# An expert stage in rounds of four pairs and nine singles, with the second half of the first rows loaded later

## The chip, the cores and the metric

The kernel runs on one core of a Trainium2 chip. The metric is the device time of one execution in microseconds (us); three runs of the kernel before are given, and one profiled execution with its trace. Engines: TensorE (PE, its weight loads PEld), VectorE (DVE), ScalarE (ACT), GpSimd (POOL) and SyncE (SP). A "q" behind a name is the engine's sequencer.

## The reference, cut to what matters

A decoder layer over 2048 tokens (4 x 512) of width 256: self-attention, an attention flow with a context, and a mixture of 160 experts, each followed by a layer norm. Each token goes to its 8 best experts; an expert is two small matrices.

```python
probs = jax.nn.sigmoid(x @ router_w.T + expert_bias[None, :])
top_w, top_idx = jax.lax.top_k(probs, 8)
top_w = top_w / (jnp.sum(top_w, axis=-1, keepdims=True) + 1e-09) * 2.5
combine = jnp.zeros((T, 160)).at[jnp.arange(T)[:, None], top_idx].set(top_w)
h1 = silu(jnp.einsum('th,eih->eti', x, w_gate))        # inner width 128
routed = jnp.einsum('eti,ehi->th', h1 * combine.T[:, :, None], w_down)
```

## The kernel before, in words

The program is four blocks one after the other, each closed by a barrier of all engines: `attend`, `mix` (context flow, router, placing of rows), `experts`, `combine`. The change lies in `experts` and in the end of `mix`.

**Pages.** In `mix` GpSimd writes each token's row (256 numbers, and the weights, codes and names of its eight experts) by indirect DMA into `row_pool`, sorted by expert in pages of 128 rows. An expert with one page left over is a *single*, two pages of one expert are a *pair*. VectorE works out the list of pairs and singles on the chip (`list_entries`), and `fill_tables` writes it into two tables: `tables.entry` (numbers of experts and of pages, read by SyncE into registers) and `tables.expert` (the names, read by VectorE). Places in the list that no expert fills name the shared expert, and their rows have destinations out of bounds, so that nothing is written for them; they are loaded, computed and sent like the others.

**Entries, halves, rounds.** An *entry* is a pair or a single: one load of weights (256 KB) and one load of rows (140 KB) for each page. A *half* is seven entries in the order single, pair, single, single, pair, single, single: two pairs and five singles, nine pages. A *round* is two halves, 14 entries and 18 pages; the buffers for weights (`e_w`) and rows (`X`) hold one round. The number of rounds is 1 + 2 x `more`, where `more` is worked out on the chip from the numbers of pairs and singles; a loop of 16 turns holds two rounds a turn and skips the turns from `more` on.

**An entry's way.** `step(at)` of each engine does, for entry n: TensorE transposes the rows (L1492), computes the gate of entry n-1 (L1503) and the down product of n-2 (L1512). VectorE copies the transposed rows to `e_xt` (L1549). ScalarE applies silu (L1563) and scales the product by the weights to `e_y` (L1570). GpSimd sends each page of n-2 to `contributions` by indirect DMA (L1583). All intermediate buffers have two places, chosen by the entry's parity.

**The pick.** At the first three entries of a half VectorE also works out weights and destinations of all nine pages of the half (L1525 to L1541). The first part waits until the rows of the whole half have landed, the third until the sends of the round before from this half have landed. ScalarE's first scaling of a half waits for it.

**SyncE's queue.** SyncE issues all loads in the order of the entries. At a half's first entry it reads 16 numbers into registers (L1389). Then for each entry: wait until the same slot's entry of the round before is transposed (at a half's first entry also until its half was picked, L1469), load the rows (L1403), wait until that entry's down product is done (L1473), load the weights (L1397). The first round's loads are issued at the end of `mix`: all weights when the tables are full, then a wait for the last dispatch (L729), then all 18 row loads; `experts` begins behind the barrier that follows (L627).

Of the kernel before, what the change touches and what calls it, by code (L numbers as in the profile page):

```python
# [53 lines left out]
PAIRS, ONES = 2, 5  # L54
ENTRIES = PAIRS + ONES
SLOTS = 2 * PAIRS + ONES
PAIRED = (False, True, False, False, True, False, False)
LISTED = 16
PAGES = EXPERTS + UNITS
HALVES = 2  # L60
RING_E = HALVES * ENTRIES
PAGES_E = HALVES * SLOTS
BODIES = 33
COLUMN = tuple(sum(PAIRED[:j]) if PAIRED[j] else PAIRS + j - sum(PAIRED[:j]) for j in range(ENTRIES))
PLACE_OF = tuple(2 * c if c < PAIRS else PAIRS + c for c in COLUMN)
# [447 lines left out]
class Order:  # L513
# [6 lines left out]
    def do(self, ins):  # L520
        self.n += 1
        ins.then_inc(self.sem, 1)
# [95 lines left out]
def mix(nc, inputs, x, ctx_t, ctx_r, od, rows, place, dispatch, last_sent, tables, w, pool, pool_filled, spent):  # L618
# [8 lines left out]
    with ExitStack() as ctx:  # L627
# [72 lines left out]
        def _(sp):  # L700
# [20 lines left out]
            listed = [tables.half(h) for h in range(HALVES)]  # L721
            for h in range(HALVES):
                for j in range(ENTRIES):
                    tables.load_weights(sp, w, h * ENTRIES + j, listed[h][0][COLUMN[j]])

# [4 lines left out]
            for h in range(HALVES):  # L730
                for j in range(ENTRIES):
                    tables.load_rows(sp, pool, h * ENTRIES + j, listed[h][1])

# [299 lines left out]
        def _(dve):  # L1033
# [32 lines left out]
            def step(n, part_b, part_c, part_a):  # L1066
# [116 lines left out]
                def list_entries():  # L1183
# [71 lines left out]
                    do(nc.vector.tensor_scalar(last_i[:, 0:1], pairs_to[:, EXPERTS - 1:], float(PAIRS * HALVES - 1), None, ALU.add))  # L1255
                    do(nc.vector.tensor_scalar(last_i[:, 1:2], odds_to[:, EXPERTS - 1:], float(ONES * HALVES - 1), 205.0,
# [3 lines left out]
                    do(nc.vector.tensor_scalar(last_i[:, 1:2], last_i[:, 1:2], 11, None, ALU.arith_shift_right))  # L1260
# [5 lines left out]
                def fill_tables():  # L1266
                    dve.wait_ge(tables_spread, 1)
                    halves = EXPERTS // ONES
                    in_pairs = lambda i: ps[:, 2, i * P:(i + 1) * P].rearrange("p (h a) -> p h a", a=PAIRS)
                    alone = lambda i: ps[:, 3, i * P:i * P + EXPERTS].rearrange("p (h a) -> p h a", a=ONES)  # L1270
                    both = tables.entry[:, 0:P // PAIRS, ENTRIES:ENTRIES + 2 * PAIRS].rearrange("p h (a k) -> p h a k", k=2)
                    do(nc.vector.tensor_copy(tables.entry[:, 0:P // PAIRS, 0:PAIRS], in_pairs(0)))
                    do(nc.vector.tensor_copy(tables.entry[:, 0:halves, PAIRS:ENTRIES], alone(0)))
                    for i in range(2):
                        do(nc.vector.tensor_copy(both[:, :, :, i], in_pairs(1 + i)))
                    do(nc.vector.tensor_copy(tables.entry[:, 0:halves, ENTRIES + 2 * PAIRS:], alone(2)))
                    names = tables.expert[:, 0:P // PAIRS, 0:2 * PAIRS].rearrange("p h (a k) -> p h a k", k=2)
                    for i in range(2):
                        do(nc.vector.tensor_scalar(names[:, :, :, i], in_pairs(0), -1.0, float(EXPERTS), ALU.mult, ALU.add))
                    do(nc.vector.tensor_scalar(tables.expert[:, 0:halves, 2 * PAIRS:], alone(0), -1.0, float(EXPERTS),  # L1280
                                               ALU.mult, ALU.add))
                    sync()
# [91 lines left out]
class Tables:  # L1374
# [3 lines left out]
    def __init__(self, nc, ctx, X):  # L1378
        self.nc, self.X = nc, X
        sb = lambda n, s, d: ctx.enter_context(nc.sbuf_tensor(n, s, d))  # L1380
        self.entry = sb("t_entry", [P, BODIES * HALVES, LISTED], I32)
        self.expert = sb("t_expert", [P, BODIES * HALVES, SLOTS], I32)
# [4 lines left out]
    def half(self, h):  # L1387

        listed = self.nc.values_load_multi_w_load_instructions(  # L1389
            self.entry[0:1, bass.ds(h, 1)].rearrange("a h e -> a (h e)"), engines=[mybir.EngineType.SP], min_val=0,  # L1390
# [3 lines left out]
        return [expert(e) for e in listed[:ENTRIES]], listed[ENTRIES:]  # L1394
# [4 lines left out]
    def load_rows(self, sp, pool, slot, pages):  # L1399
        j = slot % ENTRIES  # L1400
        for k in range(1 + PAIRED[j]):
            column = PLACE_OF[j] + k
            sp.dma_start(self.X[:, slot // ENTRIES * SLOTS + column],  # L1403
                         pool[bass.ds(pages[column] * P, P)]).then_inc(self.x_in[slot], 16)


def experts(nc, tokens, tables, w, pool, contrib):
# [5 lines left out]
    ORDERED = 5  # L1413
    pages_of = [1 + pair for pair in PAIRED]
    pages_before = [sum(pages_of[:j]) for j in range(ENTRIES)]
    at_half = lambda at: at.i * HALVES + at.k // ENTRIES
    at_entry = lambda at: at.slot % ENTRIES
    pages = lambda at: pages_of[at_entry(at)]
    page = lambda at: at.slot // ENTRIES * SLOTS + PLACE_OF[at_entry(at)]
    pages_done = lambda at: at.i * PAGES_E + at.k // ENTRIES * SLOTS + pages_before[at_entry(at)]  # L1420
    half = lambda at: at.slot // ENTRIES
    ALL = BODIES * RING_E
    with ExitStack() as ctx:
# [6 lines left out]
        same, chosen_w, chosen_d = (sb(f"e_{n}", [P, SLOTS, TOP_K]) for n in ("same", "chosen_w", "chosen_d"))  # L1430
        slot = sb("e_slot", [P, SLOTS])
        XT, G = sb("e_xt", [P, 2, DC * 2 * P]), sb("e_g", [P, 2, 2 * P])
        psX, psG, psY = (ctx.enter_context(nc.psum_tensor(f"e_ps{n}", [P, 2, S], F32)) for n in "xgy")
# [21 lines left out]
        def _(sp):  # L1455
            listed = {}

            def step(at):
                h, j = half(at), at_entry(at)
                if at.first(RING_E):  # L1460
                    return
                if j == 0:
                    listed[h] = tables.half(at_half(at))
                v = listed[h][0][COLUMN[j]]
# [5 lines left out]
                tables.load_rows(sp, pool, at.slot, listed[h][1])  # L1470
# [6 lines left out]
            for h in range(HALVES):  # L1477
                sp.wait_ge(sent[h], more * (16 * SLOTS) + 16 * SLOTS)
# [4 lines left out]
        def _(pe):  # L1483
            def step(at):
                if at.within(ALL):
                    pe.wait_ge(x_in[at.slot], 16 * pages(at) * at.uses())
                    if not at.first(2):
                        pe.wait_ge(xt_done, at.n - 1)
                    n = pages(at)
                    for c in range(DC):  # L1490
                        for k in range(n):
                            last = nc.tensor.transpose(psX[:, at.k % 2, (c * n + k) * P:(c * n + k + 1) * P],  # L1492
                                                       X[:, page(at) + k, c * P:(c + 1) * P], ident)
                    last.then_inc(turned, 1)
                f = at.back(1)
                if f.within(ALL):
                    pe.wait_ge(w_in[f.slot], 16 * f.uses())
                    pe.wait_ge(xt_done, at.n)
                    if not f.first(2):
                        pe.wait_ge(silu_done, at.n - 2)  # L1500
                    n = pages(f) * P
                    for c in range(DC):
                        last = nc.tensor.matmul(psG[:, f.k % 2, 0:n], W[:, f.slot, c * INTER:(c + 1) * INTER],  # L1503
                                                XT[:, f.k % 2, c * n:(c + 1) * n], start=c == 0, stop=c == DC - 1)
                    last.then_inc(gated, 1)
                f = at.back(2)
                if f.within(ALL):
                    pe.wait_ge(silu_done, at.n - 1)
                    if not f.first(2):
                        pe.wait_ge(y_done, pages_done(at.back(3)))  # L1510
                    for k in range(pages(f)):
                        last = nc.tensor.matmul(psY[:, f.k % 2, k * D:(k + 1) * D], G[:, f.k % 2, k * P:(k + 1) * P],  # L1512
                                                W[:, f.slot, DC * INTER:], start=True, stop=True)
                    last.then_inc(downed, 1)
            run(pe, step, 2)
# [255 lines left out]
```

## Time and profile before

| | us |
|---|---|
| three runs, median (lowest to highest) | 963.47 (961.55 to 964.27) |
| the profiled execution, its own time | 961.62 |
| its span | 959.80 |
| dispatch of rows by GpSimd ends, in the span | 579.9 |
| first transposes of the experts' stage | 592.3 |
| last send of GpSimd ends | 899.2 |
| first matrix product of `combine` | 904.7 |

Over the whole span TensorE is busy 83%, VectorE 53%, ScalarE 45%, GpSimd 40%, and the DMA engines move 227 GB/s. The page's second part shows the span in 40 slices; the experts' stage is the slices 25 to 37, where TensorE has nines and eights, GpSimd sevens, and the DMA engines nines. How to read it: shares over the span mix stages with different limits, so the rows below are taken from the experts' stage and from its two ends alone; an idle time is put down to what ended it, and "issue" is a time for which the profile shows nothing that was waited for.

### The profile page before, as it was taken

The numbers are of one execution on the slowest core, as the hardware profiler recorded it, in microseconds if no ns is written. First come the engines' busy times: TensorE is split into PE (matmuls) and PEld (weight loads), VectorE is DVE, ScalarE is ACT, GpSimd is POOL, SyncE is SP. The second block draws the span as 40 slices with busy tenths as digits, with TensorE's granted clock in tenths as the row PEclk, the third lists the DMA queues.
The fourth block names the chain that finished last, engine by engine and source line by source line (L and its number), as shares of the span: only waits on it lengthen the run. The fifth ranks groups of instructions, "written<-read, shape, count | busy, mean of one in ns | idle before, by whom it ended". The sixth has DMA issues, their size and how long they took to land. (4 is left out here: it accounts for less than half of the span.)

```text
span 959.8 us, 16403 instructions
## 1 busy us (share of the span) xinstructions
PE 800.7 (83%) x4010; PEld 533.0 (56%) x4010; DVE 506.0 (53%) x1284; ACT 431.2 (45%) x914; POOL 382.5 (40%) x380
## 2 busy tenths in 40 slices
PE   8999999999976888989798013998989998898495
PEld 4443333334324574748465012887878887776384
DVE  2688787787604247585755931443434333333076
ACT  2257776777762434251612000655555555555011
POOL 9000000000000000376667771777777777777300
PEclk9999999999996997999989655999999999999698
DMA  6998876887551110333222265999999999995594
GB/s 246 324 317 287 287 264 237 288 279 236 208 208 44 44 45 23 113 125 113 90 102 102 96 237 177 326 324 319 320 331 320 343 313 331 331 338 201 197 424 188
DMA packets 114624, 218.32 MB, mean 227 GB/s; under 512 B 28759, under 2 KB 61057, under 8 KB 108304
## 3 DMA queue, kind: packets, MB, share of 16 engines
q1 hardware_dynamic: 95088, 180.44, 55.6%
q0 software_dynamic: 17376, 35.20, 9.9%
q10 hardware_dynamic: 2112, 2.10, 0.6%
q8 instruction: 22, 0.36, 0.2%
q14 instruction: 26, 0.21, 0.1%
HBM read 128.63 MB, written 102.89 MB: 241 GB/s over the span
## 5 line engine op out<-in xcount | busy, mean ns | idle before, releaser
L1583 POOL DMA_INDIRECT contributions<-e_y,e_dest x234 | 228.4, 976 | 90.9 <-issue 53.0
L1709 POOL DMA_INDIRECT row_pool<-rows,places x128 | 131.5, 1028 | 159.9 <-issue 136.0
L1549 DVE COPY e_xt<-e_psx 128x256 f32<-128x256 f32 (+1 forms) x182 | 91.1, 500 | 162.2 <-PE e_psx L1492 151.4
L500 DVE TENSOR_REDUCE a_mx<-a_psS 128x2 f32<-128x1024 f32 x128 | 152.0, 1218 | 32.3 <-PE a_psS L323 32.1
L1503 PE MATMUL e_psg<-e_xt,e_w 128*128 128x128 f32 (+1 forms) x728 | 140.5, 317 | 30.6 <-DVE e_xt L1549 24.1
L458 ACT ACTIVATE a_e<-a_psT 128x512 f32<-128x512 f32 x256 | 137.9, 596 | 53.8 <-PE a_psT L353 50.0
L1512 PE MATMUL e_psy<-e_w,e_g 128*128 128x256 f32 x468 | 134.7, 389 | 0.0
L1563 ACT ACTIVATE e_g<-e_psg 128x128 f32<-128x128 f32 (+1 forms) x182 | 56.1, 308 | 167.4 <-PE e_psg L1503 162.9
L1503 PEld LDWEIGHTS e_psg<-e_xt,e_w 128*128 128x128 f32 x728 | 107.9, 198 | 38.6 <-DVE e_xt L1549 28.4
L1570 ACT ACTIVATE e_y<-e_psy,e_weight 128x256 f32<-128x256 f32 x234 | 105.3, 473 | 49.9 <-PE e_psy L1512 40.8
L1492 PE MATMUL e_psx<-m_c,rows 128*128 128x128 f32 x468 | 83.0, 279 | 35.1 <-PEq L627 35.1
L737 POOL MEMSET m_ones<- 128x128 bf16 (+2 forms) x3 | 0.5, 219 | 264.9 <-POOLq L147 264.9
L353 PE MATMUL a_psT<-a_q,a_k 128*128 128x512 f32 x256 | 98.6, 456 | 3.7 <-ACT a_e L458 1.8
L1492 PEld LDWEIGHTS e_psx<-m_c,rows 128*128 128x128 f32 x468 | 64.2, 144 | 54.3 <-issue 36.3
L1512 PEld LDWEIGHTS e_psy<-e_w,e_g 128*128 128x128 f32 x468 | 81.3, 196 | 6.4 <-issue 0.4
L353 PEld LDWEIGHTS a_psT<-a_q,a_k 128*128 128x128 f32 x256 | 41.2, 187 | 78.3 <-ACT a_e L458 42.1
L364 PE MATMUL a_psO<-a_e,a_v 128*32 128x512 f32 x512 | 68.2, 605 | 0.0
L323 PE MATMUL a_psS<-a_k,a_q 64*128 64x512 f32 x256 | 64.1, 497 | 0.0
L323 PEld LDWEIGHTS a_psS<-a_k,a_q 64*128 64x128 f32 x256 | 23.8, 183 | 43.2 <-issue 26.9
L859 PE MATMUL m_ps<-m_ct,m_et 128*128 128x512 f32 x64 | 35.0, 698 | 6.2 <-ACT m_et L964 6.2
L891 PE MATMUL m_ps<-m_at,m_cr 128*128 128x512 f32 x64 | 37.7, 745 | 2.7 <-ACT m_at L989 2.7
L1647 PE MATMUL c_ps<-c_c,m_c 128*128 128x256 f32 x160 | 38.9, 392 | 0.1
(258 smaller groups left out, 934.6 us busy)
## 6 DMA issues: line engine op xcount, KB each, us to landing
e_w<-w SPq DMA_DIRECT2D x182, 256.0 KB
row_pool<-fill SPq DMA_DIRECT2D x32, 1260.0 KB, 7.2
rows<-row_pool SPq DMA_DIRECT2D x234, 140.0 KB
c_c<-contributions SPq DMA_DIRECT2D x16, 1024.0 KB, 15.3
a_k<-k_parts SPq DMA_DIRECT2D x64, 128.0 KB, 3.5
a_q<-q_parts SPq DMA_DIRECT2D x32, 128.0 KB, 4.1
a_q<-q_parts SPq DMA_DIRECT2D x64, 64.0 KB, 3.5
contributions<-e_y,e_dest POOLq DMA_INDIRECT x234
```

Source lines behind the costliest of these rows:

```text
L323: last = nc.tensor.matmul(psS[:, pair, 1 - u], Q[main(u), at.slot, hh, qt * P:(qt + 1) * P], K[main(u), at.slot, hh], start=True, stop=True)
L353: nc.tensor.matmul(psT[:, BANK[k]], K[:, at.slot, hh, kt * P:(kt + 1) * P], Q[:, at.slot, hh], start=True, stop=True).then_inc(rescored, 1)
L364: last = nc.tensor.matmul(psO[rows], V[:, at.n // NG, kt, head * 2 * DH:(head + 1) * 2 * DH], E[:, kt * HG + hh], start=kt == 0, stop=kt = ...
L458: nc.scalar.activation(E[:, i], psT[:, BANK[i]], ACT.Exp, scale=DH ** -0.5).then_inc(expd, 1)
L500: nc.vector.tensor_reduce(mx[:, at.slot, qt, 2 * DH * pair::HALF], psS[:, pair], AX, ALU.max).then_inc(maxed, 1)
L1492: last = nc.tensor.transpose(psX[:, at.k % 2, (c * n + k) * P:(c * n + k + 1) * P], X[:, page(at) + k, c * P:(c + 1) * P], ident)
L1503: last = nc.tensor.matmul(psG[:, f.k % 2, 0:n], W[:, f.slot, c * INTER:(c + 1) * INTER], XT[:, f.k % 2, c * n:(c + 1) * n], start=c == 0, ...
L1512: last = nc.tensor.matmul(psY[:, f.k % 2, k * D:(k + 1) * D], G[:, f.k % 2, k * P:(k + 1) * P], W[:, f.slot, DC * INTER:], start=True, sto ...
L1549: nc.vector.tensor_copy(XT[:, at.k % 2, 0:n], psX[:, at.k % 2, 0:n]).then_inc(xt_done, 1)
L1570: nc.scalar.activation(Y[:, page(f) + k], psY[:, f.k % 2, k * D:(k + 1) * D], ACT.Copy, scale=weight[:, page(f) + k:page(f) + k + 1]).then ...
L1583: nc.gpsimd.indirect_dma_start(out=contrib, out_offset=bass.IndirectOffsetOnAxis(ap=dest[:, page(f) + k:page(f) + k + 1], axis=0), in_=Y[: ...
L1709: nc.gpsimd.indirect_dma_start(out=pool, out_offset=bass.IndirectOffsetOnAxis(ap=place[:, b, t, k:k + 1], axis=0), in_=rows[:, b, t], in_o ...
```

## The change: what it does

- A round becomes 13 entries with four pairs and nine singles, 17 pages (`PAIRS, ONES = 4, 9`). The halves are unequal: entries 0 to 6 (nine pages) and 7 to 12 (eight pages). The tables have one line for a round instead of one for a half; pairs come first in it, then singles, then the page numbers. `more` is worked out with the new numbers; a turn of the loop holds two rounds, as before.
- SyncE reads one round's line of 30 numbers at slot 0 (`tables.body`), instead of 16 numbers for each half.
- The end of `mix` loads the weights of 13 entries and the rows of entries 0 to 6 alone. SyncE's part of `experts` begins with reading line 0 again and loading the rows of entries 7 to 12, without a wait; then the rounds follow as before.
- TensorE computes the gate of entry n-2 and the down product of n-4 at step n (`GATE_LAG`, `DOWN_LAG`); ScalarE and GpSimd follow, and four steps instead of two drain the pipeline behind the loop. `e_psx` gets four banks, `e_psg` and `e_psy` keep two; `e_xt` and `e_g` get seven places. Places go by the slot, and as 13 is no multiple of them, `before` works out for each slot how many entries back its place was last used.
- The pick is done at the second, third and fourth entry of a half.
- `fill_tables` has eleven instructions instead of eight, of 0.3 us each.

```diff
-PAIRS, ONES = 2, 5
-PAIRED = (False, True, False, False, True, False, False)
+PAIRS, ONES = 4, 9
+PAIRED = (False, True, False, False, True, False, False, False, True, False, False, True, False)
+RING_E = PAIRS + ONES
+PAGES_E = 2 * PAIRS + ONES
+ENTRIES_OF = (range(0, 7), range(7, RING_E))
+PAGES_OF = (slice(0, 9), slice(9, PAGES_E))
+LISTED = RING_E + PAGES_E
...
-            for h in range(HALVES):
-                for j in range(ENTRIES):
-                    tables.load_rows(sp, pool, h * ENTRIES + j, listed[h][1])
+            for j in ENTRIES_OF[0]:
+                tables.load_rows(sp, pool, j, listed[1])
...
-                    do(nc.vector.tensor_scalar(last_i[:, 0:1], pairs_to[:, EXPERTS - 1:], float(PAIRS * HALVES - 1), None, ALU.add))
-                    do(nc.vector.tensor_scalar(last_i[:, 1:2], odds_to[:, EXPERTS - 1:], float(ONES * HALVES - 1), 205.0,
+                    do(nc.vector.tensor_scalar(last_i[:, 0:1], pairs_to[:, EXPERTS - 1:], float(PAIRS - 1), None, ALU.add))
+                    do(nc.vector.tensor_scalar(last_i[:, 1:2], odds_to[:, EXPERTS - 1:], float(ONES - 1), 57.0,
...
+    GATE_LAG, DOWN_LAG = 2, 4
+    def before(banks):
+
+        bank = lambda j: j % RING_E % banks
+        return [next(d for d in range(1, RING_E + 1) if bank(j - d) == bank(j)) for j in range(RING_E)]
+    XT_RING = 7
+    X_BANKS, G_BANKS, Y_BANKS = 4, 2, 2
+    x_back, g_back, y_back, xt_back = (before(n) for n in (X_BANKS, G_BANKS, Y_BANKS, XT_RING))
...
                 h, j = half(at), at_entry(at)
+                if at.slot == 0:
+                    listed[0] = tables.body(body(at))
                 if at.first(RING_E):
+                    if h > 0:
+                        tables.load_rows(sp, pool, at.slot, listed[0][1])
                     return
-                if j == 0:
-                    listed[h] = tables.half(at_half(at))
...
-                    if not at.first(2):
-                        pe.wait_ge(xt_done, at.n - 1)
+                    if not at.first(x_back[at.slot]):
+                        pe.wait_ge(xt_done, at.n - (x_back[at.slot] - 1))
...
-                f = at.back(1)
+                f = at.back(GATE_LAG)
...
-                f = at.back(2)
+                f = at.back(DOWN_LAG)
...
-                if at_entry(at) < 3:
-                    pick(at, at_entry(at))
+                if 1 <= at_entry(at) < 4:
+                    pick(at, at_entry(at) - 1)
```

## Rows read from the trace of the kernel before

**Rows 1.** Windows, one stretch: busy us (instructions) by engine, PE clock, DMA share, GB/s
```profile
700.00:750.00 50.00, 45.36 (x281) 39.64 (x280) 18.23 (x54) 26.93 (x71) 38.11 (x40) 0.97 1.00 332
```

**Rows 2.** One line's instructions (L1583): duration ns min/median/max, first and last start
```profile
L1583 POOL DMA_INDIRECT contributions<-e_y,e_dest x234: 972/976/1037, 599.2 to 898.2; - x117
```

**Rows 3.** Order of time, POOL, first sends: start, us, what, idle before
```profile
599.17 0.97 POOL L1583 DMA_INDIRECT contributions<-e_y,e_dest  x1 [19.28 <-ACT e_y L1570]
601.04 0.97 POOL L1583 DMA_INDIRECT contributions<-e_y,e_dest  x1 [0.89 <-ACT e_y L1570]
```

**Rows 4.** Order of time, POOL, the last send
```profile
898.21 0.98 POOL L1583 DMA_INDIRECT contributions<-e_y,e_dest  x1 [0.30 <-issue]
```

**Rows 5.** Waits of SP's queue, 540 to 900: us in total, times, longest
```profile
SPq L729 <- DMA row_pool<-rows,places: 10.2, 1, 10.2
SPq L1469 <- DVE e_dest L1541: 2.6, 1, 2.6
SPq L1473 <- PE e_psy L1512: 1.0, 1, 1.0
```

**Rows 6.** Order of time, SP's queue, around a half's first entry
```profile
746.12 0.33 SPq L1403 DMA_DIRECT2D rows<-row_pool  x1
746.71 0.33 SPq L1397 DMA_DIRECT2D e_w<-w  x1
748.84 0.33 SPq L1403 DMA_DIRECT2D rows<-row_pool  x1
749.43 0.33 SPq L1397 DMA_DIRECT2D e_w<-w  x1
750.10 0.86 SPq L1403 DMA_DIRECT2D rows<-row_pool  x2
751.21 0.33 SPq L1397 DMA_DIRECT2D e_w<-w  x1
751.88 0.33 SPq L1403 DMA_DIRECT2D rows<-row_pool  x1
```

**Rows 7.** DMA queues, 620 to 860: packets, MB, share of 16 engines
```profile
q1 hardware_dynamic: 47601, 64.62, 83.5%
q0 software_dynamic: 8973, 13.58, 15.1%
```

**Rows 8.** Order of time, DVE and ACT, one half's pick and its first product
```profile
750.57 0.23 DVE L1525 TENSOR_TENSOR e_same<-rows,t_expert 128x72 f32<-128x72 int32 x1 [2.90 <-DMA rows<-row_pool]
...
754.37 0.47 ACT L1570 ACTIVATE e_y<-e_psy,e_weight 128x256 f32<-128x256 f32 x1 [0.55 <-PE e_psy L1512]
```

**Rows 9.** DMA queue of the sends, 877 to 888
```profile
q0 software_dynamic: 423, 0.53, 13.1%
```

**Rows 10.** Order of time, SP's queue, the first ring's row loads
```profile
581.65 15.08 SPq L1403 DMA_DIRECT2D rows<-row_pool  x19
```

**Rows 11.** One line's instructions (L627, the barrier): duration ns, first and last start
```profile
L627 POOLq DRAIN  x1: 20405/20405/20405, 564.8 to 564.8; - x1
L627 SPq DRAIN  x1: 128/128/128, 591.0 to 591.0; - x1
```

**Rows 12.** Order of time, PE, the stage's first steps
```profile
592.28 1.54 PE L1492 MATMUL e_psx<-m_c,rows 128*128 128x128 f32 x6 [35.05 <-PEq L627]
593.61 1.16 PE L1503 MATMUL e_psg<-e_xt,e_w 128*128 128x128 f32 x4
594.56 0.63 PE L1492 MATMUL e_psx<-m_c,rows 128*128 128x128 f32 x2
...
596.70 1.06 PE L1512 MATMUL e_psy<-e_w,e_g 128*128 128x256 f32 x2
```

**Rows 13.** Windows, the stage's first 6 us
```profile
591.00:597.00 6.00, 4.72 (x17) 4.24 (x18) 2.41 (x9) 0.34 (x2) 0.00 (x0) 0.50 0.26 78
```

**Rows 14.** One line's instructions (L1389, the read of 16 numbers)
```profile
L1389 SPq TENSOR_LOAD <-t_entry x26: 971/1208/1399, 560.1 to 862.5; - x26
```

**Rows 15.** Order of time, PE, behind the loop
```profile
891.74 1.22 PE L1503 MATMUL e_psg<-e_xt,e_w 128*128 128x128 f32 x4 [6.56 <-issue]
```

More of the change, by code:

```diff
@@ L720, in _ @@
             sp.wait_ge(tables_done, 1)
-            listed = [tables.half(h) for h in range(HALVES)]
-            for h in range(HALVES):
-                for j in range(ENTRIES):
-                    tables.load_weights(sp, w, h * ENTRIES + j, listed[h][0][COLUMN[j]])
+            listed = tables.body(0)
+            for j in range(RING_E):
+                tables.load_weights(sp, w, j, listed[0][COLUMN[j]])
             for r in range(2):
@@ L1272, in fill_tables @@
                     do(nc.vector.tensor_copy(tables.entry[:, 0:P // PAIRS, 0:PAIRS], in_pairs(0)))
-                    do(nc.vector.tensor_copy(tables.entry[:, 0:halves, PAIRS:ENTRIES], alone(0)))
+                    do(nc.vector.tensor_copy(tables.entry[:, 0:full, PAIRS:RING_E], alone(0)))
                     for i in range(2):
-                        do(nc.vector.tensor_copy(both[:, :, :, i], in_pairs(1 + i)))
-                    do(nc.vector.tensor_copy(tables.entry[:, 0:halves, ENTRIES + 2 * PAIRS:], alone(2)))
@@ L1277, in fill_tables @@
[L1277 to L1281, printed above, removed]
+                        at = RING_E + i * PAIRS
@@ new lines, in fill_tables @@
+                        do(nc.vector.tensor_copy(tables.entry[:, 0:P // PAIRS, at:at + PAIRS], in_pairs(1 + i)))
+                    do(nc.vector.tensor_copy(tables.entry[:, 0:full, RING_E + 2 * PAIRS:], alone(2)))
+                    pairs_to_here = ones_to_here = 0
+                    for h in range(HALVES):
+                        own, first = ENTRIES_OF[h], PAGES_OF[h].start
+                        pairs_here = sum(PAIRED[own.start:own.stop])
+                        ones_here = len(own) - pairs_here
+                        names = tables.expert[:, 0:P // PAIRS, first:first + 2 * pairs_here].rearrange("p h (a k) -> p h a k", k=2)
+                        for i in range(2):
+                            do(nc.vector.tensor_scalar(names[:, :, :, i], in_pairs(0)[:, :, pairs_to_here:pairs_to_here + pairs_here],
+                                                       -1.0, float(EXPERTS), ALU.mult, ALU.add))
+                        do(nc.vector.tensor_scalar(tables.expert[:, 0:full, first + 2 * pairs_here:PAGES_OF[h].stop],
+                                                   alone(0)[:, :, ones_to_here:ones_to_here + ones_here],
+                                                   -1.0, float(EXPERTS), ALU.mult, ALU.add))
+                        pairs_to_here, ones_to_here = pairs_to_here + pairs_here, ones_to_here + ones_here
@@ L1587, in step @@
                             oob_is_err=False).then_inc(sent[half(f)], 16)
[L1588 removed]
+            more = run(pool_eng, step, DOWN_LAG)
             for h in range(HALVES):
[L1590 removed]
+                pool_eng.wait_ge(sent[h], more * (16 * pages_in[h]) + 16 * pages_in[h])
 class Tokens:
```

152 lines of the change are left out of this document (77 added, 75 removed).

## The prediction

> **What bounds the kernel now.** I first read the busy time of each engine in stretches of 50 us. In the experts' stage TensorE is busy 45.36 of 50 us and the DMA engines nearly always, while GpSimd shows only 38.11 us [rows 1]. By busy time GpSimd looks idle for a quarter of the stage. The order in time says otherwise: each of the 234 indirect sends takes 0.976 us [rows 2], and from the second send (601.04) to the last (898.21) there are 232 intervals, 297.17 / 232 = 1.281 us each [rows 3, 4]. The 0.30 us ahead of the last send are put down to issue, not to a missing page, and the mean leaves no room for a longer gap elsewhere. So GpSimd is a full server: one page costs 1.281 us, 0.98 of work and 0.30 between, and the stage lasts as long as its first send plus 233 such intervals. A send of an empty page is no cheaper: the last one belongs to an entry that carries no expert (below), and takes 0.98 like the others [rows 4].
>
> Two more servers run almost level with it. SyncE issues all loads. In the whole stage it waits on a semaphore for 2.6 and 1.0 us, at the start, and then never [rows 5]: it issues at its own speed. A single costs 0.59 from rows to weights and 0.67 from weights to the next rows, a pair 1.11 and 0.67, and the first entry of a half 2.13 instead of 0.67, because sixteen numbers are read into registers [rows 6]. A round of before (10 singles, 4 pairs, two reads) is then 10 x 1.26 + 4 x 1.78 + 2 x 1.46 = 22.6 us, against 18 x 1.281 = 23.06 on GpSimd. The DMA engines are 83.5 + 15.1 = 98.6% busy [rows 7]. But the last rows of the half that was picked at 750.57 had been issued at 746.12 [rows 6, 8], 4.4 us earlier, so the queue is short.
>
> **The rounds.** The reference's router, evaluated on its inputs, gives 52 pairs of pages and 116 single pages. Before, a round holds 4 pairs and 10 singles, so 13 rounds are needed by the pairs (52 / 4), and 13 x 18 = 234 is the count of sends [rows 2]. 130 - 116 = 14 singles are empty and stand at the end. The writes agree: from 877 to 888 the sends bring 0.53 MB, four full pages of 128 KB, the pairs of one half, and nothing from its singles [rows 9]. After, 52 / 4 = 13 and 116 / 9 = 12.9, again 13 rounds, now of 17 pages: 221 sends, 169 weight loads and 221 row loads. One single is empty instead of 14.
>
> **Removed: 13 sends.** 13 x 1.281 = 16.65 us, all on the path, as long as GpSimd stays full.
>
> **The first ring's rows.** Before, SyncE issues 18 row loads from 581.65 [rows 10] and reaches the block's end at 591.0 [rows 11], 0.52 us each. The other engines are released after that, and TensorE starts at 592.28 [rows 12]. After, nine loads stand ahead of the barrier: 581.65 + 9 x 0.52 = 586.3. GpSimd's own drain ends at 564.8 + 20.4 = 585.2 [rows 11], just before, so it doesn't take the place of the removed stall; it would if half of the nine went too. TensorE starts at about 587.6, 4.7 us earlier. The first nine pages have been issued by then and their landing takes about 4 us from issue (as above), so the first pick, now at the second entry, finds them or waits a fraction of a microsecond.
>
> The other eight loads come after the barrier on SyncE, behind a second read of the list: 30 numbers at 1.46 / 16 each are 2.7 us (bounds below), then 8 x 0.52 = 4.2. They are issued between about 590 and 594. The first down product comes 4.4 us after TensorE's start before [rows 12] and about 6.9 after (next part), in its fifth step; the eighth entry is transposed three steps later, some 3 us, at about 597, and its half is picked one step after that. Covered by about 3 us. The reload of slot 0 then starts at 594 plus another read, 596.7. Before, it waited for the first pick until about 596.2 (the 2.6 us of [rows 5]) and for the first down product until 598, so SyncE loses nothing.
>
> **The longer lag.** Gate products now run two entries behind the transposes and down products four, where it was one and two. Ahead of the first down product stand in addition one single's transposes, one pair's, and one single's gate. At the start's granted clock of 0.50, the level of 1.2 GHz [rows 13], they take 0.63 + 2 x 0.63 + 1.16 = 3.05 us [rows 12]; at full clock half of that, 1.5. I take 2.5, because the clock has been low until after the first down product before and the added work begins inside that stretch. First send: 599.17 - 4.7 + 2.5 = 597.0, a gain of 2.2 us (1.6 to 3.2). The wait of 0.6 us between the first and second send [rows 3] may go or stay; I leave it.
>
> In the steady state the lag only takes waits from TensorE, which isn't the bound. The new banks repeat at the ring's end (13 entries on 4 and 2 banks), so one entry a round waits for the one just before it. Between the two stand a gate and a down product, about 1 us; if uncovered it is under 1 us a round on an engine with 9% to spare [rows 1]. I take nothing, bound 0 to 0.5 us a round.
>
> **SyncE after.** 9 x 1.26 + 4 x 1.78 = 18.5 us, plus one read of 30 numbers. From the row of 16 numbers (0.97 to 1.40 us, [rows 14]) the read itself is 1.2 if the count doesn't matter, 2.3 in proportion, 2.6 at the slowest; with the overhead of [rows 6] I take 2.7. Sum 21.2 against 17 x 1.281 = 21.78 on GpSimd: SyncE stays the faster one by 0.6 us a round. It would set the pace if the read took more than 3.3 us.
>
> Each load now depends on older events: the weights of an entry wait for the down product 13 entries back, which runs four steps late, and the next rows queue behind those weights on SyncE. The prefetch distance falls from 12 or 13 steps to 9 or 10. Of these about 8 remain for the last rows of a half, since its pick needs all rows of that half: some 10 pages of GpSimd's time, 13 us, against 4.4 for landing plus 4 to 5 from pick to send (750.57 to 754.84 until a first product stands ready, [rows 8]). Covered by about 4 us.
>
> **The end.** Before, TensorE stood idle 6.56 us after the last turn of the loop [rows 15], with two pages still to compute, and GpSimd didn't notice, having a stock. After, five pages are left behind that gap. The stock is bounded, since a half's destinations are rewritten only when its former sends have landed: at most the other half's sends, 8 x 1.28 = 10.2 us, less a landing of some 2. Needed are the 6.56 and some 4 for the first gate, down product and copy after it, less the three pages of the last half that are ready before the gap, 3.8: about 7. I take no loss; bounds 0 to 4 us.
>
> Three more small vector instructions fill the tables. They lie ahead of SyncE's wait of 10.2 us for the last dispatch [rows 5], so they cost nothing; without it, about 1 us. One weight load less before that wait is hidden the same way.
>
> **Sum.** -16.65 - 2.2 = -18.85 on the profiled execution's 961.62 us (span 959.8): 942.8. The median of the three runs is 963.47, 1.85 above the profiled one; carried over, 944.6 us.
>
> **A rule against it.** The DMA engines are hardly ever free [rows 1, 7]. The Trainium skill, DMA: Bandwidth & Descriptors, section "Issuing engines are not separate DMA queues", says that all issuers share the 16 DMA engines and that the time to start a transfer is usually small beside the transfer. By it the DMA engines are the bound, not GpSimd's or SyncE's issue; the trace speaks against that with a landing time of 4.4 us and sends that never wait. What it would give is the first rival.
>
> **Rivals.**
> 1. The DMA engines set the pace. For: 98.6% busy. Against: see above. Then 13 x (256 + 140) KB = 5.27 MB go, at 64.62 + 13.58 = 78.2 MB in 240 us [rows 7] 16.2 us, and the start gives only what the first reload gains, 0 to 0.5: 947.
> 2. The end runs dry: five pages behind the gap. For: the 6.56 us. Against: the stock. 1 to 4 us lost: 945.5 to 949.
> 3. The start gives nothing, because the barrier waits for another engine or the lag costs all of 3 us and the first picks wait for rows: 946.8.
> 4. Slower or no change: the shorter prefetch distance leaves GpSimd without pages once in each round. Place: the pick of a half, which waits for its last rows. It begins where rows land 9 us after issue (now 4.4) or SyncE's read takes over 3.3 us, and eats all of the gain at 18.85 / 13 = 1.45 us a round, that is landing at about 10.5 us or a read of 4.8. At 2 us a round the time is 971. For it: the vector engine already waits for rows up to 2.90 us [rows 8]. Against: those waits never reached GpSimd.
> 5. The rounds don't shrink: over 117 singles or 52 pairs would mean 15 rounds, 255 sends and +21 x 1.281 - 2.2: 988. The counts above speak against it; the chip's rounding would have to add two pages.
>
> **How the numbers follow.** Forecast 0.67 (own range 942 to 947), rival 1 0.10, rival 2 0.11, rival 3 0.05, rival 4 0.06 (two thirds of it slower, the rest near no change or a small gain), rival 5 0.01. About 0.3%, some 3 us, is what can be told from no change here. Faster 0.93, same 0.02, slower 0.05. The range 941.5 to 950 takes in the forecast, rivals 1 to 3 and the spread of the medians; it leaves out rivals 4 and 5 and the tails.
>
> **What would show it.** Right: 221 sends at 1.28 us with no longer gap, the first at about 597; TensorE's first transposes near 587.6; 169 weight loads; SyncE's read of the list between 2 and 3 us. Wrong: gaps over 0.30 us ahead of the sends at the begin of halves (rival 4), or in the last five (rival 2); TensorE's start later than 589 (rival 3); rows landing ever later through the stage (rival 1). The step I trust least is the start.

## The result, and the profile after

The changed kernel takes 976.05 us (median of 9 runs, 973.29 to 978.7), the kernel before beside it 964.3 (10 runs, 961.55 to 966.6): a ratio of 1.012, 95% interval 1.010 to 1.014. The forecast was 944.6 us. It is slower, and 31.5 us from the forecast.

The profiled execution has 975.16 us, span 973.3. Its time can be cut at four moments that both kernels have. Each is read from the order of time (start of the last dispatch send, first and last send of the experts' stage, first product of `combine`); the last two columns are two kernels of the experiments below.

| us | forecast | before | after | after, list lines of 32 | and the drain one barrier later |
|---|---|---|---|---|---|
| last dispatch send to first send | -2.2 | 20.25 | 16.06 | 16.03 | 16.06 |
| first send to last send | -16.65 | 299.04 | 308.77 | 283.92 | 283.96 |
| last send to first product of `combine` | 0 | 6.52 | 11.62 | 11.60 | 6.62 |
| sum against before | -18.85 | | +10.64 | -14.26 | -19.17 |
| difference of the medians | | | +11.75 | -14.53 | -18.32 |

So the start came out better than forecast, the stage lost 9.7 us where it should have gained 16.65, and 5.1 us went at a place that the forecast had at nothing. The part ahead of the last dispatch isn't touched by the difference: that send begins at 578.92 in the first profile of the kernel before, at 582.06 after, and at 585.55 in a profile of the kernel before with another barrier behind the stage (below), so this is spread. That last profile gives 19.11, 298.03 and 6.63 for the three rows, so the column "before" is good to about 1 us a row.

GpSimd first, in order of time (start, us, what, idle before it); the answers to [rows 2 to 4]. There are 221 sends, as forecast, of 0.97 us each. But gaps have come between them, 18 that are 0.17 us or more over the usual 0.30, and together 27 us over it. The pair of rows at 814 shows two of the wide ones (the widest is 3.71, at 671).

```profile
582.06 0.97 POOL L1743 DMA_INDIRECT row_pool<-rows,places  x1 [0.30 <-issue]
598.12 0.97 POOL L1617 DMA_INDIRECT contributions<-e_y,e_dest  x1 [15.09 <-ACT e_y L1604]
599.62 0.97 POOL L1617 DMA_INDIRECT contributions<-e_y,e_dest  x1 [0.53 <-ACT e_y L1604]
...
814.21 0.97 POOL L1617 DMA_INDIRECT contributions<-e_y,e_dest  x1 [3.66 <-ACT e_y L1604]
817.10 0.97 POOL L1617 DMA_INDIRECT contributions<-e_y,e_dest  x1 [1.92 <-ACT e_y L1604]
...
906.89 0.97 POOL L1617 DMA_INDIRECT contributions<-e_y,e_dest  x1 [0.30 <-issue]
```

Who made it wait? At the wide ones ScalarE's product, behind the pick on VectorE, which waits for rows, here 6.05 us (before up to 3.5). One gap is of another kind: 2.21 us ahead of the 114th send, at 758.28, where the product had long been there (below).

```profile
809.99 0.23 DVE L1559 TENSOR_TENSOR e_same<-rows,t_expert 128x72 f32<-128x72 int32 x1 [6.05 <-DMA rows<-row_pool]
```

Were the rows late because the DMA engines were full? The windows and the queues, the answers to [rows 1, 7], say no: the DMA share has fallen from 1.00 to 0.85, and the loads' queue from 83.5% to 74.3%.

```profile
700.00:750.00 50.00, 43.05 (x251) 36.38 (x249) 16.73 (x51) 23.78 (x62) 34.70 (x37) 0.93 0.85 283
```
```profile
q1 hardware_dynamic: 43155, 58.40, 74.3%
q0 software_dynamic: 8165, 12.65, 14.5%
```

They were issued late. SyncE's queue in order of time, the answer to [rows 6]: from the last weights of a round (646.11) to the first rows of the next it is 8.24 us at the begin of a loop's turn, and 3.07 in the middle of one (672.35 to 675.42).

```profile
646.11 0.33 SPq L1414 DMA_DIRECT2D e_w<-w  x1
654.35 0.33 SPq L1420 DMA_DIRECT2D rows<-row_pool  x1
654.93 0.33 SPq L1414 DMA_DIRECT2D e_w<-w  x1
...
672.35 0.33 SPq L1414 DMA_DIRECT2D e_w<-w  x1
675.42 0.33 SPq L1420 DMA_DIRECT2D rows<-row_pool  x1
```

Nor did it wait on a semaphore there. Its waits from the end of `mix` to the last send, as in [rows 5], are 10.7 us for the dispatch and 5.3 for the last sends, at the two ends. What lies in the 8.24 us is the read of the list, line L1406 (duration in ns, minimum, median and maximum, then first and last start): all 14 reads, the one at 647.2, the one at 672.8.

```profile
L1406 SPq TENSOR_LOAD <-t_entry x14: 2062/2542/7230, 563.5 to 862.8; - x14
...
L1406 SPq TENSOR_LOAD <-t_entry x1: 6702/6702/6702, 647.2 to 647.2; - x1
...
L1406 SPq TENSOR_LOAD <-t_entry x1: 2110/2110/2110, 672.8 to 672.8; - x1
```

Six of the 14 reads take 6.5 to 7.2 us, the first of each turn of the loop; the other eight 2.06 to 2.60. From the second slow read (647.2) on it is 47.1 to 47.7 us from one to the next, 47.45 in the mean, for 34 pages that cost GpSimd 34 x 1.281 = 43.55. SyncE sets the pace, by some 4 us in each of the six turns.

The ends. TensorE starts at 590.69, 8.6 us after the last dispatch begins, where it was 13.4. The window of [rows 13] begins 1.3 us ahead of TensorE's first work; over the first 6 us from its own start the granted clock is 0.50 before, the level of 1.2 GHz, and 0.64 after, with TensorE busy through both. First TensorE's start after, then the two windows, before and after:

```profile
590.69 1.96 PE L1525 MATMUL e_psx<-m_c,rows 128*128 128x128 f32 x8 [30.26 <-PEq L638]
```
```profile
592.28:598.28 6.00, 6.00 (x22) 5.23 (x23) 2.47 (x10) 1.14 (x3) 0.00 (x0) 0.50 0.18 46
...
590.69:596.69 6.00, 6.00 (x30) 5.55 (x31) 3.44 (x11) 0.94 (x3) 0.00 (x0) 0.64 0.51 139
```

At the stage's other end GpSimd's drain at the barrier takes 9.05 us, and all engines wait for it: SyncE's own drain is over at 913.3, GpSimd's at 918.2. In the kernel before it took 1.53 us and ended ahead of SyncE's. After, then before:

```profile
L1450 POOLq DRAIN  x1: 9046/9046/9046, 909.2 to 909.2; - x1
L1450 SPq DRAIN  x1: 125/125/125, 913.2 to 913.2; - x1
```
```profile
L1423 POOLq DRAIN  x1: 1532/1532/1532, 900.5 to 900.5; - x1
...
L1423 SPq DRAIN  x1: 122/122/122, 904.3 to 904.3; - x1
```

### The profile page after: what moved, and what is told of

It is laid out like the page before. It is cut to its first block and busy times, and to the rows that moved or that the text cites. A ratio compares the mean times of both kernels' runs of the same rounds, so it can differ in the third digit from the quotient of the medians.

```text
span 973.3 us, 15868 instructions
## 1 busy us (share of the span) xinstructions
PE 804.5 (83%) x3906; PEld 529.4 (54%) x3906; DVE 498.9 (51%) x1274; ACT 422.5 (43%) x888; POOL 368.8 (38%) x367
## 5 line engine op out<-in xcount | busy, mean ns | idle before, releaser
L1617 POOL DMA_INDIRECT contributions<-e_y,e_dest x221 | 215.1, 973 | 109.8 <-ACT e_y L1604 61.9
L1583 DVE COPY e_xt<-e_psx 128x256 f32<-128x256 f32 (+1 forms) x169 | 84.8, 506 | 150.6 <-PE e_psx L1525 147.9
L1536 PE MATMUL e_psg<-e_xt,e_w 128*128 128x128 f32 (+1 forms) x676 | 137.7, 330 | 28.5 <-DVE e_xt L1583 22.8
L1545 PE MATMUL e_psy<-e_w,e_g 128*128 128x256 f32 x442 | 132.3, 404 | 0.0
L1597 ACT ACTIVATE e_g<-e_psg 128x128 f32<-128x128 f32 (+1 forms) x169 | 52.3, 310 | 180.6 <-PE e_psg L1536 173.1
L1536 PEld LDWEIGHTS e_psg<-e_xt,e_w 128*128 128x128 f32 x676 | 105.8, 207 | 36.0 <-DVE e_xt L1583 25.2
L1604 ACT ACTIVATE e_y<-e_psy,e_weight 128x256 f32<-128x256 f32 x221 | 98.8, 472 | 51.0 <-PE e_psy L1545 47.1
L1525 PEld LDWEIGHTS e_psx<-m_c,rows 128*128 128x128 f32 x442 | 60.4, 148 | 66.8 <-issue 43.5
L1559 DVE TENSOR_TENSOR e_same<-rows,t_expert 128x72 f32<-128x72 int32 (+1 forms) x26 | 6.0, 230 | 68.1 <-DMA rows<-row_pool 68.1
```

The source lines that it names most:

```text
L1525: last = nc.tensor.transpose(ps_x(at, (c * n + k) * P, (c * n + k + 1) * P), X[:, page(at) + k, c * P:(c + 1) * P], ident)
L1536: last = nc.tensor.matmul(ps_g(f, n), W[:, f.slot, c * INTER:(c + 1) * INTER], XT[:, f.slot % XT_RING, c * n:(c + 1) * n], start=c == 0, s ...
L1545: last = nc.tensor.matmul(ps_y(f, k), G[:, f.slot % XT_RING, k * P:(k + 1) * P], W[:, f.slot, DC * INTER:], start=True, stop=True)
L1583: nc.vector.tensor_copy(XT[:, at.slot % XT_RING, 0:n], ps_x(at, 0, n)).then_inc(xt_done, 1)
L1604: nc.scalar.activation(Y[:, page(f) + k], ps_y(f, k), ACT.Copy, scale=weight[:, page(f) + k:page(f) + k + 1]).then_inc(y_done, 1)
L1617: nc.gpsimd.indirect_dma_start(out=contrib, out_offset=bass.IndirectOffsetOnAxis(ap=dest[:, page(f) + k:page(f) + k + 1], axis=0), in_=Y[: ...
```

## The experiments

Two theories fit the slow reads, and the trace alone can't part them. The list's lines have become 30 numbers, 120 bytes, where they were 64 bytes. Counted from the table's start, odd lines then begin 8 bytes off a multiple of 16, even ones on it (theory A). But as round 0 stands ahead of the loop, odd lines are also the first of each turn, read right behind the loop's branch (theory B). Theory B has a rule behind it: the Trainium skill, Runtime: NRT & Kernel Launch, section "Instruction fetch mechanics", says that a taken branch whose target is not at hand stalls for a fetch of code. Theory C is the forecast's rival 4 in its other form: the shorter prefetch distance starves GpSimd.

### Lines of 32 numbers

```diff
+LINE = 32
-        self.entry = sb("t_entry", [P, BODIES, LISTED], I32)
+        self.entry = sb("t_entry", [P, BODIES, LINE], I32)[:, :, 0:LISTED]
```

> The changed kernel with the list's lines 32 numbers apart instead of 30 (still 30 are read). Theory A (place of the line): a read of 30 numbers costs 2.1 to 2.6 us where the line begins at a multiple of 16 bytes, and 6.5 to 7.2 us where it begins 8 bytes off, as every odd line of 120 bytes does. Then all 14 reads take 2.1 to 2.6 us, SyncE's round falls to 21.2 us, GpSimd's 21.8 us sets the pace again, the 220 intervals from first to last send take 282 us instead of 308.8, and the time is 976 - 27 = 949 us (945 to 953). Theory B (place in the loop): the read right behind the loop's branch is slow when it has 30 numbers; then six reads stay at 6.5 to 7.2 us and the time at 976. Theory C (prefetch distance): the longer lag between transposes and down products starves GpSimd, whatever the reads take; then the reads may change, but the time stays within 970 to 978.

Measured: 948.73 us (947.48 to 952.29), ratio to the kernel before 0.986 (0.982 to 0.990). All 14 reads are fast, those behind the branch too:

```profile
L1407 SPq TENSOR_LOAD <-t_entry x14: 2069/2286/2639, 561.8 to 833.6; - x14
```

Theory A holds to the microsecond. B is out: nothing about the branch has changed. C is out as a main cause: the lags are those of the changed kernel. Two of the gaps between sends are left, 2.7 us together: 0.2 ahead of the second send and 2.4 ahead of the 114th. That one is not a matter of rows that come late. When the 114th send begins, ScalarE has finished 119 pages and 113 have been sent. The first line is GpSimd's order of time; the second counts the work on `e_y` until then, of ScalarE and of GpSimd.

```profile
743.56 0.97 POOL L1618 DMA_INDIRECT contributions<-e_y,e_dest  x1 [2.75 <-issue]
...
595.00:743.56 148.56, 53.39 (x119) 109.99 (x113) 0.98 0.96 323
```

The 114th send has such a gap, 2.2 to 3.0 us, in all eleven kernels with the changed rounds, and an ordinary 0.30 in the kernel before. What holds GpSimd there stays open.

### The whole list moved by 8 bytes

```diff
-        self.entry = sb("t_entry", [P, BODIES, LISTED], I32)
+        self.entry = sb("t_entry", [P, 2 + BODIES * LISTED], I32)[:, 2:].rearrange("p (b l) -> p b l", l=LISTED)
```

> The changed kernel with the whole list moved by two numbers (8 bytes), lines 30 apart as before. Theory A: now the even lines are off. The reads of line 0 (both of them) and of lines 2 to 12, in the middle of a turn, take 6.5 to 7.2 us, those of lines 1 to 11, right behind the loop's branch, 2.1 to 2.6. SyncE loses as much a turn as it does in the changed kernel, and the second read of line 0 delays the second half's first rows by 4.5 us: 976 to 982 us. Theory B: no change, the reads behind the branch stay slow, the others fast, 976. Theory C: 976 and says nothing on the reads.

Measured: 984.01 us (981.11 to 986.74). The slow reads have changed places. Of the two below the first is behind the branch (line 3), the second in the middle of the turn (line 4). Eight are slow now, 6.1 to 7.6 us, and six fast.

```profile
L1406 SPq TENSOR_LOAD <-t_entry x1: 2531/2531/2531, 654.8 to 654.8; - x1
...
L1406 SPq TENSOR_LOAD <-t_entry x1: 6703/6703/6703, 676.7 to 676.7; - x1
```

The time is 2 us over the upper end that was expected; the reads are as theory A has them, all 14.

### The kernel before with lines of 18 numbers

```diff
+LINE = 18
-        self.entry = sb("t_entry", [P, BODIES * HALVES, LISTED], I32)
+        self.entry = sb("t_entry", [P, BODIES * HALVES, LINE], I32)[:, :, 0:LISTED]
```

> The kernel before with its list's lines 18 numbers apart instead of 16 (still 16 are read), so that every second half's line begins 8 bytes off a multiple of 16. Theory A: the second half's read takes 16 x 6.7 / 30 = 3.6 us instead of 1.2; SyncE's round of 22.6 us becomes 25.0 against GpSimd's 23.06, so 12 rounds lose 1.9 us each: 964 + 23 = 987 us (975 to 995). Theory B: 16 numbers were never slow behind the branch, and the distance changes nothing: 964. Theory C: 964.

Measured: 997.18 us (994.32 to 998.17), ratio 1.035 (1.031 to 1.039). So the mistake can be made in the old kernel too, with nothing else of the change. Every second read is slow, 3.6 to 4.3 us, here one of each kind. The forecast of 987 had all of them at 3.6; the time is 2 us over the upper end of its range (995).

```profile
L1390 SPq TENSOR_LOAD <-t_entry x1: 981/981/981, 651.6 to 651.6; - x1
...
L1390 SPq TENSOR_LOAD <-t_entry x1: 3982/3982/3982, 662.9 to 662.9; - x1
```

### The short lags back, with lines of 32

```diff
-    GATE_LAG, DOWN_LAG = 2, 4
+    GATE_LAG, DOWN_LAG = 1, 2
```

> As with lines of 32 numbers, and the lags of the kernel before (gate one entry, down product two entries behind the transposes). Theory A: GpSimd sets the pace either way; the first send comes up to 1 us earlier, so 945 to 950 us, within 3 us of the lines of 32 alone. Theory C: with the short lag back the prefetch distance is that of the kernel before, so only this kernel comes down to about 947, and the lines of 32 alone stay near 976.

Measured: 950.02 us (949.61 to 950.61), no less than with the long lags. The first send begins 16.51 us after the last dispatch send (580.51), against 16.03 with the long lags, where up to 1 us earlier was expected. That doesn't show that the lag is free. The first down product comes 4.41 us after TensorE's start here (589.14 to 593.55) and 5.39 with the long lags (589.00 to 594.39), 1.0 earlier. But ScalarE's first product then waits 1.46 us for the pick (`e_dest`), which the change has moved one entry later. So this run takes back the lag and meets the later pick in its place. GpSimd's first send, TensorE's first down product and ScalarE's first product from it:

```profile
597.02 0.97 POOL L1618 DMA_INDIRECT contributions<-e_y,e_dest  x1 [15.54 <-ACT e_y L1605]
...
593.55 0.83 PE L1546 MATMUL e_psy<-e_w,e_g 128*128 128x256 f32 x2
...
595.64 0.48 ACT L1605 ACTIVATE e_y<-e_psy,e_weight 128x256 f32<-128x256 f32 x1 [1.46 <-DVE e_dest L1576]
```

### All of the first rows ahead of the barrier again

```diff
-            for j in ENTRIES_OF[0]:
+            for j in range(RING_E):
                 tables.load_rows(sp, pool, j, listed[1])
```

(and SyncE's part of the experts' block begins as in the kernel before)

> Lines of 32 numbers, and the first ring's 13 entries of rows all loaded ahead of the barrier as in the kernel before (no second read of line 0, no row loads at the begin of SyncE's part of the experts' block). If the moved loads are worth what was forecast, the barrier opens 8 x 0.52 = 4.2 us later, TensorE starts 12.8 us after the last dispatch send begins instead of 8.6, the first send comes 3.5 to 4.5 us later, and the time is 948.7 + 4 = 953 us (951 to 954). If the moved loads only shifted the wait to the first picks, the first send and the time stay within 1 us of 948.7.

Measured: 952.27 us (951.51 to 954.83), 3.5 more than lines of 32 alone. The last dispatch send begins at 579.75, the first send 19.85 us later:

```profile
599.60 0.97 POOL L1616 DMA_INDIRECT contributions<-e_y,e_dest  x1 [18.88 <-ACT e_y L1603]
```

So the moved row loads are worth 3.8 us at the first send (TensorE starts 12.83 us after the last dispatch send begins, against 8.62).

### What the drain hangs on

With lines of 32 the time was still 4.1 us over the forecast, and the drain still 9.05. Three kernels put 1, 13 and 40 empty sends behind the last one:

```diff
             more = run(pool_eng, step, DOWN_LAG)
+            pool_eng.wait_ge(nowhere_set, 1)
+            for _ in range(13):
+                nc.gpsimd.indirect_dma_start(
+                    out=contrib, out_offset=bass.IndirectOffsetOnAxis(ap=nowhere[:, 0:1], axis=0),
+                    in_=Y[:, 0], in_offset=None, bounds_check=TOKENS * TOP_K - 1, oob_is_err=False).then_inc(sent_nowhere, 16)
+            pool_eng.wait_ge(sent_nowhere, 16 * 13)
```

(`nowhere` is a column of destinations out of bounds, written by VectorE; its lines are left out here)

> Lines of 32 numbers, and behind GpSimd's last send one more whose destinations are all out of bounds, and which GpSimd waits for before the block's end (no data is changed). GpSimd's drain at the block's end takes 9.05 us in every kernel with 221 sends and 1.53 in every kernel with 234. Theory D1 (something of the block, not of the sends): still 9.05, starting about 1.3 us later: 950 us. Theory D2 (what the last sends left to do: the kernels with 234 sends end with many empty ones): a little shorter than 9.05. Theory D3 (the number of sends): another value, 0 to 15 us; if it falls under 3 us, SyncE sets the barrier and the time is 944 to 946.

> The same with 13 more empty sends, 234 in all as in the kernel before. Their cost is 13 x 1.28 = 16.6 us in front of the drain. Theory D1: drain 9.05, 948.7 + 16.6 = 965 us. Theories D2 and D3: drain 1.53 as in the kernel before, 965 - 7.5 = 958 us.

> Lines of 32 numbers and 40 more empty sends, 261 in all. The drain took 9.05 us behind 221 sends, 9.13 behind 222, 1.78 behind 234 of which the last 14 were empty, 1.53 behind the 234 of the kernel before (14 empty ones among the last 26). If its length hangs on how many sends lie in front of it at all, 261 give another value, above 3 us; if on the share of empty ones at the end, 1.5 to 1.8 again. Time 948.7 + 51 - 5 = 995 us.

Measured: 951.46 us (949.07 to 953.34), 963.74 (961.49 to 967.74), and 995.39 in one run. The drains behind 222, 234 and 261 sends, one line from each kernel:

```profile
L1451 POOLq DRAIN  x1: 9127/9127/9127, 885.2 to 885.2; - x1
```
```profile
L1451 POOLq DRAIN  x1: 1777/1777/1777, 908.9 to 908.9; - x1
```
```profile
L1451 POOLq DRAIN  x1: 3987/3987/3987, 935.0 to 935.0; - x1
```

It isn't a constant of the block (D1), and empty sends at the end don't make it short (40 of them, 3.99 us), so D2 as it was put falls. One send more, from 221 to 222, adds 0.08 us, and 27 more, from 234 to 261, add 2.21, again 0.08 each; in between it falls by 7.35. But the number of sends alone (D3) doesn't fix it either: behind the 234 of the kernel before it takes 1.53 us, behind these 234 it takes 1.78. What GpSimd does in that time stays open.

With 13 empty sends the short drain didn't bring the time down to the 958 that was expected: their last landing is waited for till 908.6, 5.0 us after the last send's end (1.1 with 221). Their queue moves nothing from 889.2 to 892.2, just behind the begin of the loads of `combine` (888.12), which SyncE issues without a wait for the empty sends. With 40 empty sends the queue stands still at the same place, from 884.5 to 888.5. The kernel before has a short drain and no such pause, so the pause doesn't tell what shortens the drain.

One more took GpSimd's wait for its own landings away (SyncE has the same wait):

```diff
-            more = run(pool_eng, step, DOWN_LAG)
-            for h in range(HALVES):
-                pool_eng.wait_ge(sent[h], more * (16 * pages_in[h]) + 16 * pages_in[h])
+            run(pool_eng, step, DOWN_LAG)
```

> Lines of 32 numbers, without GpSimd's own wait for the landing of its last sends ahead of the block's end (SyncE waits for the same landings before it reaches the barrier, so the order of the transfers is unchanged). If the drain's 9.05 us start when the last send's instruction is done, it ends 1.2 us earlier and so does the kernel: 947.5 us. If its end hangs on the landing, or on something fixed behind it, 948.7.

Measured: 948.88 us (945.24 to 950.03), no difference that the times can show. In the trace the drain begins ahead of the last sends and has a record of 13.21 us; it ends 9.06 us after the last send's end, instead of 10.35.

### The barrier without the drain

```diff
-        block = ctx.enter_context(nc.Block())
+        block = ctx.enter_context(nc.Block(no_gpsimd_drain=True))
```

(the experts' block alone)

> Lines of 32 numbers, and the barrier at the end of the experts' block without GpSimd's drain (GpSimd and SyncE still wait for the landing of all sends). In the kernel with lines of 32 alone the drain takes 9.05 us and ends at 891.65, 4.75 us behind the end of SyncE's own drain (886.77 + 0.13). If the drain holds up the combination, its first product comes about 6.3 us after the last send begins, as in the kernel before, instead of 11.6, and the time is 948.7 - 4.8 = 944 us (942.5 to 945.5). If something else of GpSimd's takes its place, 948.7.

> The kernel before with the same barrier. Its drain takes 1.53 us and ends at 902.08, before SyncE's at 904.46, so it holds up nothing: no change, 962 to 965 us. If the barrier without the drain is cheaper by itself, whatever the drain's length, some 1 to 5 us less.

Measured: with lines of 32, 944.09 us (942.77 to 946.94), ratio to the kernel before 0.979 (0.977 to 0.981), the fastest of all. In the kernel before 962.25 against 962.41, ratio 0.999 (0.998 to 1.001): nothing, as its drain was not last. SyncE is now the last at the barrier, and TensorE's first product follows it by half a microsecond. The drain itself is not gone: GpSimd does it at the next barrier (L1646), again for 9.05 us, from 890.49, beside the work of `combine`, where nothing waits for it. In the kernel before it moves in the same way and keeps its 1.53 us.

```profile
L1451 SPq DRAIN  x1: 126/126/126, 890.1 to 890.1; - x1
...
L1646 POOLq DRAIN  x1: 9046/9046/9046, 890.5 to 890.5; - x1
```
```profile
890.57 1.19 PE L1679 MATMUL c_ps<-m_o,m_c 128*128 128x256 f32 x2 [11.60 <-PEq L1451]
```

### Lines 4 bytes off

Lines of 32, and the list moved by one number.

> Lines of 32 numbers, but the whole list moved by one number, so that every line begins 4 bytes off a multiple of 16. Theory A, if any place off a multiple of 16 bytes is slow: all 14 reads take 6.5 to 7.2 us, SyncE's round 18.5 + 7 = 25.5 us against GpSimd's 21.8, and the time is 948.7 + 12 x 3.7 + 4 = about 997 us. If only a place 8 bytes off is slow, the reads take 2.1 to 2.6 and the time is 949.

Measured: 1011.08 us in one run. All reads are slow, so 4 bytes off is as bad as 8:

```profile
L1407 SPq TENSOR_LOAD <-t_entry x14: 6077/6654/7548, 561.8 to 891.5; - x14
```

The forecast of 997 took a round of SyncE as 25.5 us; sends 344.0 us apart from first to last make it 344.0 / 13 = 26.5. I had left out the 0.9 us that the read has beside it at a round's begin (8.24 from weights to rows, less 6.70 for the read and the usual 0.67).

## Why the prediction was wrong

**The failed step: the read in "SyncE after".** It took 2.7 us for 30 numbers, between 1.2 and 2.6 and something for overhead, and concluded that SyncE stays the faster one by 0.6 us a round. The fast reads are as taken (2.06 to 2.64). Every second line costs 6.5 to 7.2. The step's own condition, that SyncE sets the pace from 3.3 us on, was right, and so was the place that rival 4 gave (the pick, waiting for its half's last rows). Not weighed was that [rows 14] show one kind of read only. All 26 of them began at a multiple of 64 bytes of the table, so no count of numbers could bound the price of a line that begins elsewhere, and the change moved both the length and the places of the lines. This step is worth 308.77 - 283.92 = 24.85 us. Worked from the turns: (47.45 - 43.55) x 6 = 23.4.

**13 sends fewer.** Right: 221 sends, 13 rounds, and with the reads mended 283.92 us from first to last, 15.1 fewer (forecast 16.65). The 1.5 that are missing are most likely the gap ahead of the 114th send, 2.4 us over the usual. It isn't rival 4, as six finished pages lay ready there, and the forecast had no term for it; its cause is open.

**The first ring's rows.** Right: TensorE starts 4.7 us earlier against the last dispatch, to the tenth, and with the eight loads put back 4.2 of them go.

**The longer lag.** The mechanism was right, the size was not. It should have cost 2.5 us at the start. From TensorE's start to its first down product it is 4.41 us before, 5.42 after and 4.41 with the short lags put back: 1.0 us for the lag. From TensorE's start to the first send it is 6.89 before and 7.43 after, so only 0.5 of it are left there: the first down product takes 0.60 us after, where [rows 12] have 1.06, as the granted clock has risen by then. Before, it stood at 0.50 for the whole of the first 6 us. That is not the kernel's doing alone: in the kernel before with the other barrier the same 6 us have 0.75, with TensorE busy through them as well, and the first send comes 5.74 us after TensorE's start. Against that profile the lag costs 1.7 us and the start gives 3.0, against the first one 0.5 and 4.2. The forecast had 2.5 and 2.2. The first down product after, then the window:

```profile
596.11 0.60 PE L1545 MATMUL e_psy<-e_w,e_g 128*128 128x256 f32 x2
...
598.92:604.92 6.00, 6.00 (x31) 5.50 (x32) 2.83 (x10) 1.53 (x5) 0.27 (x1) 0.75 0.18 52
```

**The end.** Wrong, by 5.1 us, and not for the reason that rival 2 had: with the reads mended GpSimd's last sends have no gap. I looked at GpSimd's drain at the first barrier, where [rows 11] have 20.4 us, and not at the second, where it took 1.53 and was hidden. No row of before could have given its 9.05; why it has them stays open.

**The other rivals.** 1, the DMA engines as the bound: with the reads mended they are busy 0.97 of the window from 700 to 750 and the forecast's gain is there, so no. 3 and 5: no.

**Sum.** By the profiles the changed kernel is 10.64 us over the one before, where the forecast had 18.85 under it, 29.5 apart: 24.85 for the reads, 5.1 for the drain and 1.5 for the rest of the stage, less 2.0 that the start gave beyond the forecast. The other 2 us of the 31.5 lie between profiles and medians. With the reads mended and the drain moved off the path the kernel runs at 944.09, where the forecast said 944.6. That it lands so near is in part luck: the start is 2.0 us better than forecast and the stage 1.5 worse. What held is the pace and the number of the sends and the price of the row loads; the terms that were missed had rows of another kind, or none.

## What to carry to other kernels

When a table that an engine reads into registers changes its line length, look at where each line begins, not only at how many numbers are read; here two unused numbers a line are worth some 26 us. When a row bounds a cost, ask in what all rows of that group are alike (here, the place of the line): what they share, they can't bound. And at a barrier look at each engine's drain, the short ones too: one that is hidden now can be the last one after a change that shortens another path.

## What the runs showed of the hardware

- **Register reads and where the list begins.** A read of a list from SBUF into SyncE's registers took 0.97 us at least for 16 numbers and 2.06 for 30 where it began at a multiple of 16 bytes of the table: 0.24 and 0.26 us for each piece of 16 bytes. A multiple of 32 isn't needed: lines 2, 6 and 10 of the changed kernel begin 16 bytes off one and are fast (2.06 to 2.48). Begun 8 bytes off, 16 numbers took 3.6 to 4.3 us; begun 4 or 8 bytes off, 30 numbers took 6.1 to 7.6; that is 0.20 to 0.27 us for each number. That fits a read by whole pieces in the one case and by single numbers in the other; the runs show the durations, not the mechanism. The Trainium skill, Runtime: NRT & Kernel Launch, section "Instruction fetch mechanics", puts register loads at about 200 ns for each register even in bulk; the page describes them as loads from HBM. Of these reads from SBUF the slow ones come near it (6.70 us for 30), the fast ones don't (2.11).
- **GpSimd's drain** behind indirect sends was 9.05 us behind 221, 9.13 behind 222, 1.78 behind 234, 3.99 behind 261, and 1.53 behind the 234 of the kernel before: it doesn't simply grow with their number. It was the same to the nanosecond wherever the program's sends were the same (9,046 ns in seven profiles, 1,532 in three), also where the barrier with the drain stood one block later. The one profile in which GpSimd came to it ahead of the last landings has 13.21 us.
